# A graph network on one core: the running sums of layer 1 move from SBUF to PSUM

### Which function is being tuned?

```
msgs   = x[src]                                   # 200000 x 256
summed = segment_sum(msgs, dst, num_segments=N)   # edges come sorted by dst
agg    = summed / max(counts, 1)
out    = relu(agg @ W_l.T + b_l + x @ W_r.T) + x  # then layer norm
```

### What was edited?

V0 is a PSUM tile of five banks of 512 words, E0 one of one bank; in the edge stage of layer 1 the first served the background's second output buffer, the second its second transpose buffer. Now sum_rows writes column j's sum to V0 (sums_at): groups of GC = 4 columns alternate between words 0 to 1023 and 1024 to 2047, the last group of two columns goes to words 2048 to 2559. The previous sum is read from there as well, the gathered column from SBUF as before; `car` lies in E0. ScalarE copies each finished group over the gathered rows of its slot (keep_sums), eight copies of 1024 words a partition and one of 512 for each chunk; a group is copied when the first column of the next group is summed, the last one when the carry is saved. VectorE waits, ahead of a group, for the copy that last read that part of V0. SyncE's stores wait for the copies (col_copied). CA goes from 22 to 24. The background has one PSUM buffer for each purpose in layer 1, and ScalarE does one step of it after each of the first eight copies of every third chunk. The mend takes one more small copy, of `car` to SBUF.

```
-    CA = 22
+    CA = 24
+    GC = 4
+    NGC = -(-C // GC)
...
+        def sums_at(j):
+            at = (j // GC) % 2 * GC * D + j % GC * D if j < (NGC - 1) * GC else 2 * GC * D + j % GC * D
+            return V0[:, at:at + D]
+
+        car = E0[:, 0:D]
...
             def store_rows1(i, s):
-                sp.wait_ge(col_summed, c * C + CA)
+                sp.wait_ge(col_copied, c * NGC + CA // GC)
                 sp.dma_start(edge_cols(rows1, c)[:, 0:CA, :], slot1[s][:, 0:CA, :]).then_inc(r_stored[s], 16)
-                sp.wait_ge(car1_saved, c + 2)
+                sp.wait_ge(col_copied, (c + 1) * NGC)
                 sp.dma_start(edge_cols(rows1, c)[:, CA:C, :], slot1[s][:, CA:C, :]).then_inc(r_stored[s], 16)
...
+            def keep_sums(i, s, with_background):
+                c = S1 * i + s
+                for g in range(NGC):
+                    cols = slice(GC * g, min(GC * (g + 1), C))
+                    if g < NGC - 1:
+                        act.wait_ge(col_summed, c * C + GC * (g + 1) + 1)
+                    else:
+                        act.wait_ge(car1_saved, c + 2)
+                    width = (cols.stop - cols.start) * D
+                    first_word = (g % 2) * GC * D if g < NGC - 1 else 2 * GC * D
+                    act.copy(slot1[s][:, cols, :],
+                             V0[:, first_word:first_word + width].rearrange("p (c f) -> p c f", f=D)
+                             ).then_inc(col_copied, 1)
+                    if with_background and g <= GB:
+                        background_step(1, i, g)
...
+                    if j % GC == 0:
+                        g = j // GC
+                        held = (c - 1) * NGC + NGC - 2 + g if g < 2 else c * NGC + g - 1 if g < NGC - 1 else c * NGC
+                        wait(dve, col_copied, held)
...
-                    before = car if j == 0 else slot1[s][:, j - 1, :]
-                    dve.scalar_tensor_tensor(out=slot1[s][:, j, :], in0=before, scalar=keepc[:, j:j + 1],
+                    before = car if j == 0 else sums_at(j - 1)
+                    dve.scalar_tensor_tensor(out=sums_at(j), in0=before, scalar=keepc[:, j:j + 1],
                                              in1=slot1[s][:, j, :], op0=ALU.mult, op1=ALU.add
...
-                dve.tensor_copy(car, slot1[s][:, C - 1, :]).then_inc(car1_saved, 1)
+                dve.tensor_copy(car, sums_at(C - 1)).then_inc(car1_saved, 1)
...
+            mend(dve.tensor_copy(scratch[:, 512:512 + D], car), read_next=False)
```

More of the change, by code:

```diff
@@ L72, in gnn_kernel @@
     S1 = 3
-    CA = 22
+    CA = 24
+    GC = 4
+    NGC = -(-C // GC)
     LOOK = S1 * C
-    assert NG * GB == NB and NG % 2 == 0 and NCH % 2 == 0 and NG < NCH // S1 and 0 < ELAST <= COLS and NF * FW == E
+    assert CA % GC == 0 and NGC % 2 == 1 and C % GC == 2 and NG * GB == NB and NG % 2 == 0 and NCH % 2 == 0 and NG < NCH // S1 and 0 < ELAST <= COLS and NF * FW == E
     assert E <= EP and D == 2 * P
@@ L264, in gnn_kernel @@
         idx1_ready = sems("idx1_ready", S1); r_gathered = [sems(f"r_gathered{k}_", S1) for k in range(2)]
-        keepc_made = sem("keepc_made"); col_summed = sem("col_summed")
+        keepc_made = sem("keepc_made"); col_summed = sem("col_summed"); col_copied = sem("col_copied")
         r_stored = sems("r_stored", S1); car1_saved = sem("car1_saved")
@@ L541, in _ @@
             gather(got[:, :], rows1, end_i[:, 0:1], mend_dma, EP - 1)
-            pool.wait_ge(mend_dve, DA + 9)
+            pool.wait_ge(mend_dve, DA + 10)
             pool.indirect_dma_start(rows1, bass.IndirectOffsetOnAxis(ap=end_i[:, 0:1].bitcast(U32), axis=0),
@@ L627, in background @@
                 right_of = M if layer == 0 else WT[:, 1]
-                depth = 1 if layer == 0 else 2
                 def body(g):
@@ L633, in body @@
                         if b < GB:
-                            wait(pe, bg_copied[layer], GB * g + max(b + 1 - depth, 0))
+                            wait(pe, bg_copied[layer], GB * g + b)
                             for k in range(KD):
-                                mm = pe.transpose(T[b % depth][:, k * P:(k + 1) * P], xg[0][:, b, k * P:(k + 1) * P],
+                                mm = pe.transpose(T[0][:, k * P:(k + 1) * P], xg[0][:, b, k * P:(k + 1) * P],
                                                   ident[:, :])
@@ L640, in body @@
                             m = b - 1
-                            o = O[m % depth][:, 0:D]
-                            wait(pe, bg_out[layer], GB * g + max(m + 1 - depth, 0))
+                            o = O[0][:, 0:D]
+                            wait(pe, bg_out[layer], GB * g + m)
                             if layer == 1:
@@ L704, in _ @@
             background(1)
-            pe.wait_ge(mend_dve, DA + 3)
+            pe.wait_ge(mend_dve, DA + 4)
             for k in range(KD):
@@ L711, in _ @@
             mm.then_inc(mend_pe, 1)
-            pe.wait_ge(mend_dve, DA + 7)
+            pe.wait_ge(mend_dve, DA + 8)
             for k in range(KD):
@@ L763, in _, with background_step @@
                     fill(k, q)
+            def background_step(layer, g, b):
+                if b < GB:
+                    act.wait_ge(bg_turned[layer], GB * g + b + 1)
+                    act.copy(tileT[b % 2][:, 0:KD * P], T[0][:, 0:KD * P]).then_inc(bg_copied[layer], 1)
+                if b == 0:
+                    wait(act, bg_stored[layer], 16 * g)
+                else:
+                    act.wait_ge(bg_made[layer], GB * g + b)
+                    to, o = hg[0][:, b - 1, :], O[0][:, 0:D]
+                    ins = act.activation(to, o, ACT.Identity, bias=neg_step[:, 0:1]) if layer == 0 else act.copy(to, o)
+                    ins.then_inc(bg_out[layer], 1)
+                if b == GB:
+                    act.wait_ge(bg_out[layer], GB * (g + 1))
+                    act.sem_inc(bg_done[layer], 1)
             def background(layer, g):
-                depth = 1 if layer == 0 else 2
                 for b in range(GB + 1):
[L769 to L780, removed]
+                    background_step(layer, g, b)
             def weights_of_edges(i, with_background):
@@ L871, in _ @@
             node_groups(0)
-            rounds(act, NG, lambda g: background(1, g))
+            def keep_sums(i, s, with_background):
[4 more added lines that the diff above has]
+                        act.wait_ge(col_summed, c * C + GC * (g + 1) + 1)
+                    else:
+                        act.wait_ge(car1_saved, c + 2)
[6 more added lines that the diff above has]
+                        background_step(1, i, g)
+            rounds(act, NG, lambda i: [keep_sums(i, s, s == 0) for s in range(S1)])
+            for c in range(S1 * NG, NCH):
+                keep_sums(c // S1, c % S1, False)
             node_groups(1)
@@ L1268, in _ @@
             finish_stats(0, NG // 2 - 1, 1)
-            car = scratch[:, 512:512 + D]
             dve.memset(car, 0.0).then_inc(car1_saved, 1)
@@ L1318, in _ @@
             dve.sem_inc(mend_dve, 1)
-            assert m[0] == DA + 8, m[0]
+            assert m[0] == DA + 9, m[0]
             first_indices(1)
```

### What did one profiled run look like?

The page is one execution under the profiler, slowest core; times in us unless marked ns, Lnnn a source line. Parts: engine busy times, 40 slices in busy tenths (PEclk is TensorE's granted clock), DMA queues, the critical chain, the costliest instruction groups (busy, mean ns, idle before and its releaser), DMA issues. The chain is left out here.

```text
span 4748.4 us, 27163 instructions
## 1 busy us (share of the span) xinstructions
PE 968.1 (20%) x3278; PEld 660.1 (14%) x3278; DVE 2305.6 (49%) x9613; ACT 397.4 (8%) x994; POOL 3403.9 (72%) x3540
## 2 busy tenths in 40 slices
PE   3910111111121100000086111222222221112026
PEld 3910101010010000000043000111111110001025
DVE  2322665566555665556654333443434343334448
ACT  0200101010010000000033000000000000000015
POOL 2567777777777777777565777777777777777765
PEclk9955556565555555555587555555555555555569
DMA  4852333333233222222176666666666666666569
GB/s 139 282 214 72 118 99 98 103 102 117 92 100 108 94 86 76 85 78 86 62 232 207 219 218 219 213 211 226 228 218 209 231 216 220 217 217 214 204 215 329
DMA packets 350546, 791.95 MB, mean 167 GB/s; under 512 B 81558, under 2 KB 220160, under 8 KB 326964
## 3 DMA queue, kind: packets, MB, share of 16 engines
q1 hardware_dynamic: 154242, 377.42, 22.6%
q0 software_dynamic: 139424, 279.68, 19.6%
q10 hardware_dynamic: 56850, 134.56, 7.3%
HBM read 419.61 MB, written 371.83 MB: 167 GB/s over the span
## 5 line engine op out<-in xcount | busy, mean ns | idle before, releaser
L462 POOL DMA_INDIRECT sb_big<-x,sb_idx x1564 | 1525.3, 975 | 513.0 <-issue 476.4
L462 POOL DMA_INDIRECT sb_big<-zu_rows,sb_idx x1564 | 1480.6, 947 | 479.9 <-issue 476.6
L1290 DVE SCALAR_TENSOR_TENSOR sb_big<-sb_big,sb_keepc 128x256 f32<-128x256 f32 x1518 | 741.8, 489 | 533.9 <-DMA sb_big<-x,sb_idx 481.2
L636 PE MATMUL ps_T<-sb_ident,sb_xg 128*128 128x128 f32 x308 | 87.9, 382 | 2500.0 <-DMA sb_xg<-x 1408.4
L1060 DVE TENSOR_TENSOR sb_big<-ps_V,sb_big 128x2176 f32<-128x2176 f32 x46 | 111.5, 2425 | 670.8 <-DMA sb_big<-zu_rows,sb_idx 670.8
L636 PEld LDWEIGHTS ps_T<-sb_ident,sb_xg 128*128 128x128 f32 x308 | 55.5, 196 | 2544.3 <-issue 1913.2
L1290 DVE SCALAR_TENSOR_TENSOR sb_big<-sb_scratch,sb_keepc,sb_big 128x256 f32<-128x256 f32 x46 | 22.3, 484 | 699.8 <-DMA sb_big<-x,sb_idx 662.7
L1103 DVE TENSOR_TENSOR_SCAN sb_big<-ps_E,sb_big 128x34 f32<-128x34 f32 x2944 | 355.4, 204 | 1.6
L1054 DVE TENSOR_TENSOR_SCAN ps_V<-ps_V,sb_big 128x34 f32<-128x34 f32 x2944 | 354.7, 208 | 0.0
L462 POOL DMA_INDIRECT sb_hn<-rows,sb_nidx x196 | 191.7, 978 | 77.0 <-issue 57.1
L462 POOL DMA_INDIRECT sb_hn<-in_dst_dram,sb_frow_i x98 | 100.7, 1027 | 142.0 <-DVE sb_frow_i L943 106.8
(11 more groups left out here) (234 smaller groups left out, 2077.2 us busy)
## 6 DMA issues: line engine op xcount, KB each, us to landing
rows<-sb_big SPq DMA_DIRECT2D x46, 2816.0 KB, 10.1
rows<-sb_big SPq DMA_DIRECT2D x46, 1536.0 KB, 6.0
rows<-sb_big ACTq DMA_DIRECT2D x46, 1224.0 KB, 4.4
z_at_start<-sb_zero ACTq DMA_DIRECT2D x46, 1088.0 KB, 6.0
sb_big<-z_at_start SPq DMA_DIRECT2D x46, 1088.0 KB, 5.0
sb_xg<-in_x_dram SPq DMA_DIRECT2D x42, 768.0 KB
own<-sb_hn SPq DMA_DIRECT2D x28, 896.0 KB, 8.9
sb_big<-own SPq DMA_DIRECT2D x28, 896.0 KB
```

What stands on the lines that cost most here:

```text
L462: pool.indirect_dma_start(to, None, table, bass.IndirectOffsetOnAxis(ap=index.bitcast(U32), axis=0), **more).then_inc(done, 16)
L636: mm = pe.transpose(T[b % depth][:, k * P:(k + 1) * P], xg[0][:, b, k * P:(k + 1) * P], ident[:, :])
L1290: dve.scalar_tensor_tensor(out=slot1[s][:, j, :], in0=before, scalar=keepc[:, j:j + 1], in1=slot1[s][:, j, :], op0=ALU.mult, op1=ALU.add). ...
```

### How long did it take before?

| what | us |
|---|---|
| median of three runs | 4742.64 |
| lowest and highest run | 4739.92 and 4757.36 |
| the profiled execution | 4750.24 |
| its span, first to last instruction | 4748.4 |
| POOL busy | 3403.9 (72% of the span) |
| DVE busy | 2305.6 (49%) |
| PE busy | 968.1 (20%) |
| ACT busy | 397.4 (8%) |
| layer 1's gathers, first to last | 2552.8 to 4553.55 |

### What happened to the run time?

Faster: a run takes 0.87% less time than it did.

Over 19 runs of each, on several chips, the changed kernel has a median of 4713.62 us and the kernel before 4753.96 us: 40.3 us less, a ratio of 0.9913 with a 95% interval of 0.9886 to 0.9939. So it is faster, by a little under one per cent; the interval is 29 to 54 us. The range on record (4688 to 4720) holds the time; the forecast of 4700 started from a median of 4742.64 that more runs have moved up by 11 us, and the difference it gave, 42.4 us, stands beside 40.3.

A forecast was written before the change was run, and what follows sets the result against it. GpSimd's row gathers were taken to bound the kernel, in layer 1 held up by VectorE's sums with two SBUF inputs. Gathers -42.7 and stage's end +0.3 gave -42.4 us, from the median 4742.64 to 4700 us; range 4688 to 4720.

The forecast's parts named there:

- rival (a): Layer 1's gathers: part of the hold-up stays through VectorE's remaining SBUF operands, up to half the gain lost, 4722 us; chance 0.08.
- The main step: Layer 1's edge stage: sums with one SBUF input stop holding up gathers, 975 to 947-949 ns each, 42.7 us less.
- The rule that speaks against it: VectorE's two remaining SBUF copies per chunk: a float copy inside SBUF locks GpSimd out, giving back up to 22 us.
- The sum's duration: VectorE's column sums in layer 1: about 476 ns against 489, spaced 0.522 us, hidden behind the gathers.
- ScalarE's copies: Nine added copies per layer-1 chunk: wide ones 0.98 us each, hidden, VectorE not waiting for them; cost 0.
- The stores: SyncE's two stores per layer-1 chunk: about 5 us apart, at the end issued 4.6 and 9.2 us after the last gather.
- Rival (c): Layer 1's stores back to back hold up gathers beyond GpSimd's run-ahead, 276 us slower, 4977 us; chance 0.05.
- The stage's end: From layer 1's last gather to GpSimd going on: +0.3 us, bounds -1.5 to +2, stores taking 11.0 and 5.0 us.
- (b): Layer 1's gathers: hold-up comes from VectorE using the just gathered tile, or new copies cause one; 4743 us; chance 0.07.

### Why was the prediction right, and where it was not?

*The time and its spread.* That the median lies in the range is in part luck. 4713.62 is above the forecast's own bounds, 4690 to 4712; the range went up to 4720 for rival (a), which did not come true. I took the run spread as some 8 us from three runs; the 19 runs of the changed kernel go from 4693 to 4745, eight of them over 4720. The difference, 42.4 us forecast and 40.3 measured, is near by luck too: it is known to 29 to 54 us only. The better test of the mechanism is the stage itself, below.

*The gathers.* The main step held in sign, size and cause: 42.7 us expected, 42.2 measured in the group, 42.05 from the first gather to the last. The cause was argued from rows; the runs with the input alone and the output alone in PSUM show it for the sums. As I put it, an instruction with two SBUF tiles among its inputs, it was too narrow: a large copy inside SBUF with one input does the same. One row was misread, with no weight in the sum: the 481.2 us ahead of line 1290, which I put to the first part, are the wait for the second part, ahead of column 22; the first part's wait is in the group of 46 first columns, 662.7 us.

*The rule that speaks against it.* I let a copy of 0.24 us in layer 0 stand against the rule. That row was no evidence: the rule is right for long copies, and short ones cost nothing that can be seen. The sum by the rule was off in its price: I let each copy cost its full length, 22 us, and it is under 0.2. Evidence for the rule stood in the trace of before, beside the earlier trace rows. I put the whole of the long gather there on the comparison with two inputs, but a cast with one SBUF input runs right behind it:

```profile
230.95 0.97 DVE L958 CAST sb_big<-sb_big 128x1564 f32<-128x1564 int32 x1
```

The comparison ends at 231.03, the cast at 231.92 and the gather at 232.03, 0.11 us behind the cast, as behind the copies. Behind the comparison alone it would, by the 0.82 us of the other gathers, have ended at 231.85.

*The sum's duration.* 476 ns expected, 493 measured; the spacing is 17.97/33 = 0.545 us against 0.522. It is hidden, as was said.

*ScalarE's copies.* 0.98 us expected, 1.01 measured. "VectorE doesn't wait" was wrong: 56 waits, 79.2 us in all, as this row of VectorE's waits in the changed kernel shows (total, times, longest):

```profile
DVE ps_V L1323 <- ACT sb_big L894: 79.2, 56, 1.7
```

They cost nothing, since a buffer is asked for again only two chunks later: GpSimd's gaps ahead of layer 1's gathers are 476.5 us of issue, as before, and one wait of 36.8 us at the start.

*The stores.* Expected 4.6 and 9.2 us after the last gather; measured 4.9 and 9.9. Rival (c), that the gathers pile up behind them, is out for these sizes: both stores now take 10.5 us or more to land, and GpSimd doesn't wait:

```profile
rows<-sb_big SPq DMA_DIRECT2D x46, 3072.0 KB, 10.6
rows<-sb_big SPq DMA_DIRECT2D x46, 1280.0 KB, 10.5
```

*The stage's end.* This is the step that failed: +0.3 us expected, with -1.5 as its lower end; measured -2.9. I added the two stores' times as the trace of before has them, 11.0 + 5.0 us, one behind the other. But those are medians over the stage, where gathers run beside the stores; at the end there are none, and the two together needed 12.57 us. The run with the late first store shows the same 12.58 without any sum in PSUM. Within the changed kernel's stage, where gathers run beside the stores, it is 15.4 us in the median from the first store's issue to the second's landing, near my 16.0. That gathers slow the stores is argued from this, not shown by itself.

*Rivals (a) and (b).* (b) is out: layer 1's gathers are at 948 ns. Of (a), nothing measurable is left: 948 ns is 1 under the quiet gathers of the earlier trace rows.

### What carries over to other kernels?

Where GpSimd's gathers bound a stage, look at the gathers' own durations beside VectorE's instructions, and at the memory of VectorE's operands: moving one of two SBUF inputs to PSUM gave back 42 us here without making VectorE faster. The price of what stays in SBUF goes by the kind and the length of the single instruction, so long SBUF-only instructions are the ones to move or to cut. Additions with two SBUF inputs cost 3.8 us a chunk for 8 us in pieces of 2.0 us, and 1.6 for 10 us in pieces of 0.7. Copies cost 4.2 us for 9 us in pieces of 1.1 us, and nothing that can be told for 9.9 us in pieces of 0.2. A transfer time for the end of a stage has to come from a stretch without the stage's other traffic.

### What did the runs show that I had not expected?

The scatter between executions of one kernel, 50 to 60 us from the lowest to the highest, is larger than the change, and much of it lies in one place that the change doesn't touch: layer 0's node stage, where TensorE is busy nearly all the time. The stage in three profiles, the kernel before, the changed one, and the run with four additions and one input in PSUM, each from its first gather to shortly after its last:

```profile
2382.00:2516.00 134.00, 119.17 (x402) 59.36 (x402) 78.08 (x283) 55.83 (x131) 92.64 (x98) 0.87 0.80 257
```

```profile
2377.00:2504.00 127.00, 112.20 (x403) 56.19 (x403) 78.02 (x283) 56.00 (x132) 93.31 (x98) 0.93 0.84 273
```

```profile
2369.00:2549.00 180.00, 165.46 (x400) 78.71 (x400) 78.42 (x281) 55.93 (x130) 92.02 (x98) 0.61 0.60 190
```

The work is the same (78 us of VectorE, 56 of ScalarE, 92 to 93 of GpSimd), but the stage takes 134, 127 and 180 us, and TensorE's mean granted clock is 0.87, 0.93 and 0.61: it goes from 0.50 (1.2 GHz) to 1.00 (2.4 GHz) at another moment in each, some 34, 17 and 139 us after the first gather. Over the 13 profiles the stage takes 125 to 179 us from its first gather to its last; the time ahead of it varies only from 2368 to 2383 us, and that behind the mend's gather of layer 1 from 173 to 176. Of the 12.3 us by which the profile of the changed kernel began layer 1 earlier, 7 us are this, and 5 us lie ahead of the stage, whose first gather was early; the cause of these stays open. So one profile against one other would have put the change at 57 us; the stage by itself put it at 42, with its end at 45, and 19 runs of each put it at 40.
